# Local transformer on eight cores: the calls of each step written in another order on four engines, and a norm's inverse deviation spread without a diagonal

## The chip, the cores and the metric

The kernel runs on the 8 cores of one Trainium2 chip, all of which run the same program on data of their own. A core has five engines that run side by side, each with its own queue that it works through strictly in order: TensorE (PE, with its weight loads as PEld), VectorE (DVE), ScalarE (ACT), GpSimd (POOL) and SyncE (SP), which issues DMAs. They are held together by semaphores alone. The metric is the device time of the slowest core in microseconds (us).

## What is computed

Four residual blocks follow one another on `x` of 4 x 1024 x 128: full attention, a local transformer, another attention and a feed-forward block with 4-bit quantised values. The change touches the local transformer alone. Cut to what matters, it is:

```python
for i in range(6):                                       # DEPTH
    # attention over windows of 32 positions: 16 heads of 64
    q, k, v = split(shift(x) @ Wqkv[i])
    q, k = l2norm(q) * qs, l2norm(k) * ks
    q = q * cos * scale + rotate_half(q) * sin * scale
    k = k * cos / scale + rotate_half(k) * sin / scale
    x = softmax(mask(q @ k.T * 8)) @ v @ Wo[i] + x
    # feed-forward
    mu, var = mean(shift(x)), variance(shift(x))
    xn = (shift(x) - mu) / sqrt(var + 1e-5) * g + b
    a, gate = split(xn @ W1[i] + b1)
    x = a * gelu(gate) @ W2[i] + b2 + x
```

## The kernel before

`local_layers` runs the six layers. A core holds 1024 positions, cut into 8 tiles of 128 positions (`NT`), so there are 48 tiles (`TILES`), numbered through all layers. The work is a software pipeline: a loop of steps `n`, and in each step every engine calls its functions once, in an order written out by hand at the end of its `body`. In step `n`, tile `n` is projected to queries, keys and values (six chunks of 512 columns, `project(c)` on PE and `read_chunk(c)` on ACT) and its queries (side 0) and keys (side 1) are normalised and rotated; tile `n-1` is transposed and scored; tile `n-2` has its softmax weights transposed and mixed with the values; tile `n-3` is projected out and added. The feed-forward works on chunks of two tiles and takes turns: an even step is a **norm step** (norm of a chunk), the odd step behind it an **mlp step** (its two matmuls). `if on(lag)` leaves a function out where its tile does not exist.

The chain that matters for the change, for one side of one tile:

- DVE `sum_squares(c)` adds up the squares of a chunk (`lt_ss`), DVE `guard(side)` bounds them from below (`lt_ssg`).
- POOL `inverse_norms(side)` raises them to the power -1/2 (`lt_rn`).
- DVE `normalise(side)` multiplies the raw values by it (`lw_qn`).
- Then DVE `rotate_sine(side)` (two instructions, `lt_rot_s`) and POOL `rotate_cosine(side)` (`lw_rot_c`) both start from `lw_qn`; the two are added, for the queries by POOL (`lt_rot_s<-lt_rot_s,lw_rot_c`, called `rotate_queries` after the change), for the keys by DVE `rotate_keys`.

Other names: DVE `less_maximum(f)` (`lt_mx`, `lt_sub`) takes the row maximum off the scores, ACT `exponentials(f)` makes `lt_ex` of them, PE `weight_rows` transposes that, PE `mix(f)` applies it to the values (`lt_pZ`), DVE `scale_mixed(f)` divides by the sum (`lt_z_n`). POOL makes the table of sines and cosines times gains (`lt_tab_g`), and in tiles 1 to 6 of the layers 0 to 4 the low part of the next layer's weights (`lw_w_lo`), from the high part `lw_w_hi` that ACT `high_weights` makes in the same step.

In the norm's part of a norm step, DVE makes `lt_ve`, POOL its power -1/2 (`lt_rs`, 128 x 2), DVE spreads this to two diagonal matrices (line 1678; the buffer is that of `lt_fsq`), and PE multiplies a matrix of ones by them (line 1301), which gives the value of each position in every partition.

The code of the waits that are talked of:

```python
dve.wait_ge(rn_ready, 2 * n + side + 1)       # normalise(side): POOL's power is there
pool.wait_ge(guarded, 2 * n + side + 1)       # inverse_norms(side): DVE's guard is there
pool.wait_ge(qn_ready, 2 * n + side + 1)      # rotate_cosine(side)
pool.wait_ge(w_hi_ready, PIECES * (l + 1) + s)  # low part of the weights: ACT's high_weights
```

## Time and profile before

| what | value |
|---|---|
| time, median of 3 runs | 1818.85 us (1816.51 to 1829.05) |
| profiled execution, span of its slowest core | 1816.4 us |
| spans of the eight cores | 1797.7 to 1816.4 us |
| busy: PE, DVE, ACT, POOL | 77%, 78%, 51%, 47% of the span |
| local transformer, first sum of squares to the last feed-forward sum | 372.5 to 1583.6 us |

The profile is of one execution, and its rows are from the core with the longest span. A share over the whole span mixes the four blocks; what the change is worth is read from the stretch in which the steps of the local transformer run in their steady rhythm, of which 600 to 1500 us is taken. An instruction's duration runs from its start to its end, time in which it is held up at its start or on the way included; "idle before" is the time in which its engine had nothing running ahead of it.

### The profile page before, as it was taken

Reading aid. Unit: us, or ns where it says so; the run is one execution under the profiler, and the core shown is the slowest. Engines: PE = TensorE matmul, PEld = TensorE weight load, DVE = VectorE, ACT = ScalarE, POOL = GpSimd, SP = SyncE. Lnnn points to the kernel's source line nnn. Section 1 sums busy time; section 2 is a strip of 40 time slices with the busy share of each in tenths; the row PEclk is TensorE's granted clock in tenths of the full one; section 3 lists DMA queues with packets and bytes.
Section 4 is the critical chain, followed back from the end, with each engine's and each line's share of the span. In section 5 each row is a group of like instructions: output and inputs, shape, how many; then the busy total and the mean of one; then the engine's idle time right before and its main releaser. Section 6 shows DMA issues by size and latency. Waiting matters only on the chain. (4 is left out here: it accounts for less than half of the span.)

```text
span 1816.4 us, 32244 instructions; the slowest of 8 cores (1797.7 to 1816.4 us)
## 1 busy us (share of the span) xinstructions
PE 1401.6 (77%) x12045; PEld 895.8 (49%) x12045; DVE 1414.5 (78%) x2006; ACT 926.8 (51%) x1583; POOL 851.0 (47%) x479
## 2 busy tenths in 40 slices
PE   6398999757787778877788778777788888648964
PEld 4022222235566666666666666666666666412432
DVE  3476866279999999999999999999999998326625
ACT  3034655435556566665665666556566665211532
POOL 0133330267666666656666666576656655000001
PEclk8557989878989899988998998999999998765985
DMA  1320000233333334323433333333433223110000
GB/s 41 99 58 13 2 2 2 64 84 69 78 87 76 83 80 103 72 59 72 106 74 77 71 81 87 71 82 82 100 74 57 60 65 66 24 34 23 3 1 6
DMA packets 250668, 108.38 MB, mean 60 GB/s; under 512 B 230015, under 2 KB 235727, under 8 KB 250098
## 3 DMA queue, kind: packets, MB, share of 16 engines
q1 hardware_dynamic: 250322, 105.73, 25.7%
q8 instruction: 98, 1.61, 0.4%
q0 software_dynamic: 192, 0.59, 0.1%
q14 instruction: 56, 0.46, 0.1%
HBM read 77.55 MB, written 28.13 MB: 58 GB/s over the span
## 5 line engine op out<-in xcount | busy, mean ns | idle before, releaser
L1507 POOL TENSOR_TENSOR lt_rn<-lt_ssg,lt_mhalf 128x16 f32<-128x16 f32 x96 | 280.3, 2920 | 196.0 <-DVE lt_ssg L1595 196.0
L1513 POOL TENSOR_TENSOR lw_rot_c<-lw_qn,lt_tab_g 128x1024 f32<-128x1024 f32 x96 | 251.2, 2617 | 157.9 <-DVE lw_qn L1602 126.3
L633 DVE TENSOR_REDUCE att_row_max<-att_pM 128x1 f32<-128x512 f32 x352 | 220.4, 662 | 94.4 <-PE att_pM L452 75.0
L1613 DVE TENSOR_TENSOR lt_rot_s<-lw_qn,lt_tab_g 128x512 f32<-128x512 f32 x192 | 275.6, 1476 | 4.4
L563 ACT ACTIVATE att_PT<-att_pS 128x1024 f32<-128x1024 f32 (+3 forms) x192 | 167.5, 915 | 122.1 <-PE att_pS L531 92.7
L452 PE MATMUL att_pM<-att_KS,att_QS 75*128 75x512 bf16 x352 | 159.9, 462 | 74.8 <-DMA att_KS<-att_ones_row 36.2
L1602 DVE TENSOR_TENSOR lw_qn<-lt_raw,lt_rn 128x1024 f32<-128x1024 f32 x96 | 167.3, 1743 | 21.6 <-POOL lt_rn L1507 21.6
L1427 ACT ACTIVATE lt_ex<-lt_sub 128x512 f32<-128x512 f32 x96 | 60.5, 631 | 230.2 <-DVE lt_sub L1663 215.9
L1363 ACT ACTIVATE lt_raw<-lt_pP 128x512 f32<-128x512 f32 x192 | 113.8, 593 | 124.9 <-PE lt_pP L1190 122.8
L1188 PE MATMUL lt_pP<-lw_w_hi,lt_x_hi 128*128 128x512 f32 x288 | 153.8, 534 | 14.5 <-DVE lt_x_lo L1554 9.5
L1247 PE MATMUL lt_pZ<-lw_v_blk,lt_ex_t 128*32 128x128 f32 x3072 | 112.6, 291 | 62.5 <-DVE lt_XF L1572 61.4
L452 PEld LDWEIGHTS att_pM<-att_KS,att_QS 75*128 75x128 bf16 x352 | 36.1, 104 | 221.7 <-DVE att_row_max L633 121.4
L531 PE MATMUL att_pS<-att_QS,att_KS 75*128 75x512 bf16 (+3 forms) x384 | 131.4, 396 | 3.3 <-ACT att_PT L563 3.1
L1365 ACT ACTIVATE lt_sq<-lt_pP 128x512 f32<-128x512 f32 x192 | 114.6, 597 | 36.9 <-DVE lt_ss L1587 36.9
L581 POOL CAST att_shift_parts<-att_shift 16x128 bf16<-16x128 f32 x12 | 3.4, 279 | 276.3 <-DVE att_shift L643 276.3
L1247 PEld LDWEIGHTS lt_pZ<-lw_v_blk,lt_ex_t 128*32 128x32 f32 x3072 | 85.1, 115 | 84.4 <-issue 84.1
L1587 DVE TENSOR_REDUCE lt_ss<-lt_sq 128x8 f32<-128x512 f32 x192 | 123.5, 663 | 4.0 <-ACT lt_sq L1365 3.9
L1529 POOL TENSOR_TENSOR lt_rot_s<-lt_rot_s,lw_rot_c 128x1024 f32<-128x1024 f32 x48 | 124.2, 2588 | 0.0
L1189 PE MATMUL lt_pP<-lw_w_lo,lt_x_hi 128*128 128x512 f32 x288 | 120.9, 420 | 0.0
L1190 PE MATMUL lt_pP<-lw_w_hi,lt_x_lo 128*128 128x512 f32 x288 | 120.8, 420 | 0.0
L1231 PE MATMUL lt_pZ<-lt_z_t,lw_w_o 128*128 128x128 f32 x768 | 119.6, 322 | 0.0
L1231 PEld LDWEIGHTS lt_pZ<-lt_z_t,lw_w_o 128*128 128x128 f32 x768 | 116.9, 240 | 0.1
(282 smaller groups left out, 2952.9 us busy)
## 6 DMA issues: line engine op xcount, KB each, us to landing
lw_v_blk<-lt_v SPq DMA_DIRECT2D x384, 128.0 KB, 3.7
lt_v<-lt_v_sb SPq DMA_DIRECT2D x48, 512.0 KB, 2.8
lw_stage<-l_wqkv SPq DMA_DIRECT2D x30, 256.0 KB
att_QS<-q_parts SPq DMA_DIRECT2D x36, 96.0 KB
lw_w_o<-l_wo SPq DMA_DIRECT2D x6, 512.0 KB, 3.9
att_KS<-k_parts SPq DMA_DIRECT2D x12, 192.0 KB
lw_w<-l_w SPq DMA_DIRECT2D x6, 341.0 KB, 4.1
lw_w<-l_w SPq DMA_DIRECT2D x6, 192.0 KB, 4.3
```

The source lines that it names most:

```text
L452: mm = pe.matmul(pM[at % 2][:, 0:width], QS[:, qb, g, j, qt * P:(qt + 1) * P], KS[:, kg, min(j, KH - 1), kh * CH:kh * CH + width], start=T ...
L531: mm = pe.matmul(pS[h][:, k, c0:CH], KS[:, kg, min(j, KH - 1), i * P:(i + 1) * P], QS[:, qb, g, j, c0:CH], start=True, stop=not causal)
L563: act.activation(PT[:, (2 * i + h) % 4, :, c0:CH], pS[h][:, :, c0:CH], ACT.Exp).then_inc(exps, 1)
L633: dve.tensor_reduce(row_max[:, j * QSLOT + qt, kh:kh + 1], pM[at % 2][:, 0:width], AX.X, ALU.max).then_inc(max_read, 1)
L1188: pe.matmul(pP[c % 2][:, :], x_hi[n % 2][:, :], w_hi[b][:, cols], start=True, stop=False)
L1231: mm = pe.matmul(pZ[:, 0:P], w_o[l % 2][:, h], z_t[:, h], start=(h == 0), stop=(h == HP - 1))
L1247: mm = pe.matmul(pZ[w * WIN:(w + 1) * WIN, h * P:(h + 1) * P], ex_t[:, 4 * f + h, w * WIN:(w + 1) * WIN], v_blk[:, w, 4 * f + h], start=Tr ...
L1507: pool.tensor_tensor(rn[:, side], ssg[:, side], mhalf[:, :].to_broadcast([P, LH]), ALU.pow).then_inc(rn_ready, 1)
L1513: pool.tensor_tensor(rot_c[:, side], qn[:, side], bcast_mid(tab_g[:, 0, side, :], LH), ALU.mult).then_inc(rot_c_ready, 1)
L1529: pool.tensor_tensor(rot_s[:, 0], rot_s[:, 0], rot_c[:, 0], ALU.add).then_inc(rot_q_ready, 1)
L1602: dve.tensor_tensor(qn[:, side], raw[:, side], bcast_last(rn[:, side], LD), ALU.mult).then_inc(qn_ready, 1)
L1613: mm = dve.tensor_tensor(rot_s[:, side, :, 32 * h:32 * h + 32], qn[:, side, :, 32 - 32 * h:64 - 32 * h], bcast_mid(tb, LH), ALU.mult)
```

## The change

Each engine's functions are called in another order, for DVE, PE, ACT and POOL; SP keeps its order. `exponentials(1)` of ACT now runs one step later, for tile `n-2`, behind the first two chunks of the step. On POOL the low weights come third in the step, where they had been last, and the adding of the queries (`rotate_queries`) comes last. `less_maximum` is only renamed to `maximum_of`. The norm's diagonal is gone: PE now loads a column of `rs`, repeated 128 times, as its stationary operand and multiplies the identity by it, twice, and the two DVE instructions and the semaphore `f_diag` are left out. Two buffers change places in the allocation.

```diff
 PE
-                        pe.wait_ge(f_diag, k + 1)
-                        pe.matmul(pF[:, FC:2 * FC], ones[:, :], rs_diag[:, :], start=True, stop=True).then_inc(f_spread, 1)
+                        pe.wait_ge(f_rs, k + 1)
+                        for t in range(FC // P):
+                            mm = pe.matmul(pF[:, FC + t * P:FC + (t + 1) * P], rs[:, t:t + 1].to_broadcast([P, P]), ident[:, :],
+                                           start=True, stop=True)
+                        mm.then_inc(f_spread, 1)
...
                 norm(2)
-                weight_rows()
                 out_project()
                 project(2)
-                qk_rows(0)
+                weight_rows()
                 mlp(0)
                 mix(0)
                 project(3)
+                qk_rows(0)
+                project(4)
+                mlp(1)
+                norm(0)
                 qk_rows(1)
                 mix(1)
-                norm(0)
-                mlp(1)
-                project(4)
                 score(0)
-                mixed_rows()
-                norm(1)
                 mlp(2)
                 project(5)
+                norm(1)
+                mixed_rows()
+                mlp(3)
                 score(1)
-                mlp(3)
 ACT
                 read_chunk(0)
                 read_chunk(1)
+                exponentials(1, 2)
                 offset()
                 copy_weights()
                 read_chunk(2)
-                copy_queries()
                 gates(0)
                 read_chunk(3)
+                copy_queries()
                 copy_keys()
-                squares()
                 gates(1)
                 read_chunk(4)
                 high_weights()
+                gates(2)
+                squares()
                 copy_mixed()
-                gates(2)
-                exponentials(0)
+                exponentials(0, 1)
                 read_chunk(5)
-                exponentials(1)
 POOL
-                    make_table(n)
-                    inverse_norms(0)
-                    rotate_cosine(0)
-                    inverse_norms(1)
...
+                inverse_norms(0)
+                make_table()
+                low_weights()
+                rotate_cosine(0)
+                norm_power()
+                inverse_norms(1)
+                rotate_cosine(1)
+                rotate_queries()
 DVE
-                        for t in range(FC // P):
-                            mm = dve.tensor_scalar(rs_diag[:, t * P:(t + 1) * P], ident[:, :], rs[:, t:t + 1], None, ALU.mult)
-                        mm.then_inc(f_diag, 1)
...
                 norm(2)
+                close_attention()
+                sum_squares(0)
                 denominators()
-                sum_squares(0)
                 sum_squares(1)
+                scale_mixed(0)
+                rotate_keys()
+                mlp(0)
                 guard(0)
-                close_attention()
-                rotate_keys()
+                normalise(0)
+                split_next()
+                mlp(1)
+                rotate_sine(0)
+                scale_mixed(1)
+                mlp(2)
                 sum_squares(2)
-                scale_mixed(0)
-                mlp(0)
-                normalise(0)
-                rotate_sine(0)
                 sum_squares(3)
+                norm(0)
+                maximum_of(0)
+                mlp(3)
                 guard(1)
-                scale_mixed(1)
-                mlp(1)
-                less_maximum(0)
-                split_next()
-                norm(0)
-                mlp(2)
                 normalise(1)
-                norm(1)
-                less_maximum(1)
                 rotate_sine(1)
-                mlp(3)
+                maximum_of(1)
```

How the instructions then stand in the queues is shown at three places. The first is VectorE at the head of a norm step, before the change; `lt_ssg` is the guard, `lw_qn` the normalised side:

```order
L1630 TENSOR_REDUCE lt_dn<-lt_ex 128x16
L1632 RECIPROCAL lt_dinv<-lt_dn 128x16
L1587 TENSOR_REDUCE lt_ss<-lt_sq 128x8 x2
L1595 TENSOR_SCALAR lt_ssg<-lt_ss 128x16
L1572 TENSOR_TENSOR lt_XF<-lt_XA,lt_pZ 64x128 x2
L1623 TENSOR_TENSOR lt_rot_s<-lt_rot_s,lw_rot_c 128x1024
L1587 TENSOR_REDUCE lt_ss<-lt_sq 128x8
L1650 TENSOR_TENSOR lt_z_n<-lt_pZ,lt_dinv 128x512
L1602 TENSOR_TENSOR lw_qn<-lt_raw,lt_rn 128x1024
L1613 TENSOR_TENSOR lt_rot_s<-lw_qn,lt_tab_g 128x16x32 x2
```

And the same stretch of VectorE's queue after the change:

```order
L1586 TENSOR_TENSOR lt_XF<-lt_XA,lt_pZ 64x128 x2
L1601 TENSOR_REDUCE lt_ss<-lt_sq 128x8
L1644 TENSOR_REDUCE lt_dn<-lt_ex 128x16
L1646 RECIPROCAL lt_dinv<-lt_dn 128x16
L1601 TENSOR_REDUCE lt_ss<-lt_sq 128x8
L1664 TENSOR_TENSOR lt_z_n<-lt_pZ,lt_dinv 128x512
L1637 TENSOR_TENSOR lt_rot_s<-lt_rot_s,lw_rot_c 128x1024
L1609 TENSOR_SCALAR lt_ssg<-lt_ss 128x16
L1616 TENSOR_TENSOR lw_qn<-lt_raw,lt_rn 128x1024
```

Between `lt_ssg` and `lw_qn` there stood five instructions before (six in an mlp step); now they are neighbours.

The second place is the rest of that norm step on VectorE, first before the change, where `lt_fsq<-ident,lt_rs` are the two diagonals:

```order
L1595 TENSOR_SCALAR lt_ssg<-lt_ss 128x16
L1650 TENSOR_TENSOR lt_z_n<-lt_pZ,lt_dinv 128x512
L1660 TENSOR_REDUCE lt_mx<-lt_pS 128x8
L1663 TENSOR_TENSOR lt_sub<-lt_pS,lt_mx 128x512
L1552 CAST lt_x_hi<-lt_XA 128x128
L1554 TENSOR_TENSOR lt_x_lo<-lt_XA,lt_x_hi 128x128
L1673 TENSOR_SCALAR lt_ve<-lt_pF 128x2
L1602 TENSOR_TENSOR lw_qn<-lt_raw,lt_rn 128x1024
L1678 TENSOR_SCALAR lt_fsq<-ident,lt_rs 128x128 x2
L1660 TENSOR_REDUCE lt_mx<-lt_pS 128x8
L1663 TENSOR_TENSOR lt_sub<-lt_pS,lt_mx 128x512
L1613 TENSOR_TENSOR lt_rot_s<-lw_qn,lt_tab_g 128x16x32 x2
```

And after the change:

```order
L1601 TENSOR_REDUCE lt_ss<-lt_sq 128x8 x2
L1687 TENSOR_SCALAR lt_ve<-lt_pF 128x2
L1674 TENSOR_REDUCE lt_mx<-lt_pS 128x8
L1677 TENSOR_TENSOR lt_sub<-lt_pS,lt_mx 128x512
L1609 TENSOR_SCALAR lt_ssg<-lt_ss 128x16
L1616 TENSOR_TENSOR lw_qn<-lt_raw,lt_rn 128x1024
L1627 TENSOR_TENSOR lt_rot_s<-lw_qn,lt_tab_g 128x16x32 x2
L1674 TENSOR_REDUCE lt_mx<-lt_pS 128x8
L1677 TENSOR_TENSOR lt_sub<-lt_pS,lt_mx 128x512
```

The diagonals are gone, and the second guard, which had six instructions between itself and its `lw_qn`, also stands directly ahead of it.

The third place is GpSimd in a norm step, before:

```order
L1498 TENSOR_TENSOR lt_tab_g<-lw_rotary,lw_qk_gain 128x256
L1507 TENSOR_TENSOR lt_rn<-lt_ssg,lt_mhalf 128x16
L1513 TENSOR_TENSOR lw_rot_c<-lw_qn,lt_tab_g 128x1024
L1507 TENSOR_TENSOR lt_rn<-lt_ssg,lt_mhalf 128x16
L1524 TENSOR_TENSOR lt_rs<-lt_ve,lt_mhalf 128x2
L1529 TENSOR_TENSOR lt_rot_s<-lt_rot_s,lw_rot_c 128x1024
L1513 TENSOR_TENSOR lw_rot_c<-lw_qn,lt_tab_g 128x1024
L1536 TENSOR_TENSOR lw_w_lo<-lw_stage,lw_w_hi 128x512
```

And after:

```order
L1509 TENSOR_TENSOR lt_rn<-lt_ssg,lt_mhalf 128x16
L1502 TENSOR_TENSOR lt_tab_g<-lw_rotary,lw_qk_gain 128x256
L1541 TENSOR_TENSOR lw_w_lo<-lw_stage,lw_w_hi 128x512
L1517 TENSOR_TENSOR lw_rot_c<-lw_qn,lt_tab_g 128x1024
L1526 TENSOR_TENSOR lt_rs<-lt_ve,lt_mhalf 128x2
L1509 TENSOR_TENSOR lt_rn<-lt_ssg,lt_mhalf 128x16
L1517 TENSOR_TENSOR lw_rot_c<-lw_qn,lt_tab_g 128x1024
L1533 TENSOR_TENSOR lt_rot_s<-lt_rot_s,lw_rot_c 128x1024
```

The table (`lt_tab_g`) moved behind the first power, `lw_w_lo` from the end to the third place, ahead of the first `lw_rot_c`, and the sum for the queries to the end.

## Rows read from the trace of the kernel before

**Rows 1.** The page: span, busy time by engine, VectorE in 40 slices

```profile
span 1816.4 us, 32244 instructions; the slowest of 8 cores (1797.7 to 1816.4 us)
PE 1401.6 (77%) x12045; PEld 895.8 (49%) x12045; DVE 1414.5 (78%) x2006; ACT 926.8 (51%) x1583; POOL 851.0 (47%) x479
DVE  3476866279999999999999999999999998326625
```

**Rows 2.** Busy time of each engine from 600 to 1500 us

```profile
core 3: us, PE busy (x) PEld busy (x) DVE busy (x) ACT busy (x) POOL busy (x), PEclk, DMA share, GB/s
600.00:1500.00 900.00, 724.11 (x7688) 566.31 (x7688) 836.63 (x1085) 544.79 (x996) 572.49 (x264) 0.92 0.35 78
```

**Rows 3.** VectorE's groups, 600 to 1500 us: count, busy us, mean ns, idle before

```profile
L1613 DVE TENSOR_TENSOR lt_rot_s<-lw_qn,lt_tab_g 128x512 f32<-128x512 f32 x148 | 210.2, 1461 | 3.3
L1602 DVE TENSOR_TENSOR lw_qn<-lt_raw,lt_rn 128x1024 f32<-128x1024 f32 x74 | 126.1, 1704 | 9.2 <-POOL lt_rn L1507 9.2
...
L1678 DVE TENSOR_SCALAR lt_fsq<-ident,lt_rs 128x128 f32<-128x128 f32 x36 | 84.4, 2385 | 0.6 <-POOL lt_rs L1524 0.6
L1650 DVE TENSOR_TENSOR lt_z_n<-lt_pZ,lt_dinv 128x512 f32<-128x512 f32 x74 | 51.2, 691 | 19.1 <-PE lt_pZ L1247 18.2 <-issue 0.3
...
L1623 DVE TENSOR_TENSOR lt_rot_s<-lt_rot_s,lw_rot_c 128x1024 f32<-128x1024 f32 x37 | 45.3, 1225 | 1.1
...
L1698 DVE SCALAR_TENSOR_TENSOR lt_hid<-lt_pF,lw_small,lt_gate 128x256 f32<-128x256 f32 (+1 forms) x54 | 25.9, 480 | 8.5 <-ACT lt_gate L1460 7.4
L1572 DVE TENSOR_TENSOR lt_XF<-lt_XA,lt_pZ 64x128 f32<-64x128 f32 x74 | 21.2, 286 | 10.5 <-PE lt_pZ L1231 9.4
```

**Rows 4.** Durations by line, 600 to 1500 us: ns min/median/max

```profile
L1613 DVE TENSOR_TENSOR lt_rot_s<-lw_qn,lt_tab_g x148: 677/693/2876, 603.3 to 1496.2; 128x512 f32<-128x512 f32 x148
L1602 DVE TENSOR_TENSOR lw_qn<-lt_raw,lt_rn x74: 1212/1220/3141, 599.0 to 1494.3; 128x1024 f32<-128x1024 f32 x74
L1623 DVE TENSOR_TENSOR lt_rot_s<-lt_rot_s,lw_rot_c x37: 1224/1225/1227, 611.2 to 1491.8; 128x1024 f32<-128x1024 f32 x37
L1507 POOL TENSOR_TENSOR lt_rn<-lt_ssg,lt_mhalf x74: 2897/2900/2909, 610.7 to 1499.9; 128x16 f32<-128x16 f32 x74
L1498 POOL TENSOR_TENSOR lt_tab_g<-lw_rotary,lw_qk_gain x37: 726/730/735, 606.9 to 1487.5; 128x256 f32<-128x256 f32 x37
L1536 POOL TENSOR_TENSOR lw_w_lo<-lw_stage,lw_w_hi x24: 1257/1492/1727, 604.5 to 1315.8; 128x512 fp32r<-128x512 f32 x24
```

**Rows 5.** VectorE in order of time, one norm step, and a late one

```profile
1003.98 0.17 DVE L1595 TENSOR_SCALAR lt_ssg<-lt_ss 128x16 f32<-128x16 f32 x1
...
1004.80 1.22 DVE L1623 TENSOR_TENSOR lt_rot_s<-lt_rot_s,lw_rot_c 128x1024 f32<-128x1024 f32 x1
...
1007.26 1.22 DVE L1602 TENSOR_TENSOR lw_qn<-lt_raw,lt_rn 128x1024 f32<-128x1024 f32 x1
1008.57 3.48 DVE L1613 TENSOR_TENSOR lt_rot_s<-lw_qn,lt_tab_g 128x512 f32<-128x512 f32 x2
...
1015.87 1.22 DVE L1602 TENSOR_TENSOR lw_qn<-lt_raw,lt_rn 128x1024 f32<-128x1024 f32 x1 [0.54 <-POOL lt_rn L1507]
1017.01 4.69 DVE L1678 TENSOR_SCALAR lt_fsq<-ident,lt_rs 128x128 f32<-128x128 f32 x2
...
1547.28 0.48 DVE L1678 TENSOR_SCALAR lt_fsq<-ident,lt_rs 128x128 f32<-128x128 f32 x2 [0.82 <-POOL lt_rs L1524]
```

**Rows 6.** GpSimd in order of time, the same norm step

```profile
1004.24 2.90 POOL L1507 TENSOR_TENSOR lt_rn<-lt_ssg,lt_mhalf 128x16 f32<-128x16 f32 x1 [2.99 <-DVE lt_ssg L1595]
1008.61 2.89 POOL L1513 TENSOR_TENSOR lw_rot_c<-lw_qn,lt_tab_g 128x1024 f32<-128x1024 f32 x1 [1.48 <-DVE lw_qn L1602]
...
1015.79 0.71 POOL L1524 TENSOR_TENSOR lt_rs<-lt_ve,lt_mhalf 128x2 f32<-128x2 f32 x1
1016.46 2.87 POOL L1529 TENSOR_TENSOR lt_rot_s<-lt_rot_s,lw_rot_c 128x1024 f32<-128x1024 f32 x1
1019.29 2.33 POOL L1513 TENSOR_TENSOR lw_rot_c<-lw_qn,lt_tab_g 128x1024 f32<-128x1024 f32 x1
```

**Rows 7.** ScalarE, the high weights in that step

```profile
1011.36 0.64 ACT L1380 ACTIVATE lw_w_hi<-lw_stage 128x512 fp32r<-128x512 f32 x1
```

**Rows 8.** TensorE, eight transposes of 128x128 in two places

```profile
1000.74 1.03 PE L1195 MATMUL lt_pT<-ident,lt_rot_s 128*128 128x128 f32 x8
...
1022.78 2.15 PE L1195 MATMUL lt_pT<-ident,lt_ex 128*128 128x128 f32 x8
```

More of the change, by code:

```diff
@@ L1063, in local_layers @@
         q_t = sb("q_t", [P, HP, P])
-        sub = sb("sub", [P, LH, 2 * WIN])
         ex = sb("ex", [P, LH, 2 * WIN])
         mx = sb("mx", [P, LH])
+        sub = sb("sub", [P, LH, 2 * WIN])
         dn = sb("dn", [P, LH])
@@ L1076, in local_layers @@
         rs = sb("rs", [P, FC // P])
-        rs_diag = fsq
         ln = sb("ln", [P, FC])
@@ L1100, in local_layers @@
         v_stored, v_loaded = sem("v_stored"), sem("v_loaded")
-        f_mean, f_sq, f_var, f_ve, f_rs, f_diag, f_spread, f_ln, f_xn, f_ag, f_gate, f_hid, f_out, f_added = (
-            sem(f"f_{n}") for n in ("mean", "sq", "var", "ve", "rs", "diag", "spread", "ln", "xn", "ag", "gate", "hid", "out", "added"))
+        f_mean, f_sq, f_var, f_ve, f_rs, f_spread, f_ln, f_xn, f_ag, f_gate, f_hid, f_out, f_added = (
+            sem(f"f_{n}") for n in ("mean", "sq", "var", "ve", "rs", "spread", "ln", "xn", "ag", "gate", "hid", "out", "added"))
         block = ctx.enter_context(nc.Block())
@@ L1417, in copy_keys, with exponentials @@
                         mm.then_inc(qk_evac, 1)
-                def exponentials(f):
-                    if not on(1):
+                def exponentials(f, lag):
+                    if not on(lag):
                         return
-                    m = n - 1
+                    m = n - lag
                     act.wait_ge(sub_ready, 2 * m + f + 1)
@@ L1489, in _, with make_table, inverse_norms @@
             pool.tensor_copy(mask[:, :, :], stage[:, :].rearrange("p (t n) -> p t n", n=2 * WIN)).then_inc(consts_made, 1)
-            def make_table(n):
-                l, s, _ = tile(n)
-                pool.wait_ge(gain_loaded, 16 * (l + 1))
-                pool.wait_ge(rot_s_ready, 2 * n)
-                pool.wait_ge(rot_c_ready, 2 * n)
-                pool.tensor_tensor(tab_g[:, :, :, :], rotary[:, :, s], qk_gain[:, :, :, :], ALU.mult).then_inc(tab_made, 1)
-            def body(n, on, norm_chunk, mlp_chunk):
-                if on(0):
-                    l, s, c0 = tile(n)
-                    def inverse_norms(side):
+            def body(n, on, norm_chunk, mlp_chunk):
+                l, s, c0 = tile(n)
+                def make_table():
+                    if on(0):
+                        pool.wait_ge(gain_loaded, 16 * (l + 1))
+                        pool.wait_ge(rot_s_ready, 2 * n)
+                        pool.wait_ge(rot_c_ready, 2 * n)
+                        pool.tensor_tensor(tab_g[:, :, :, :], rotary[:, :, s], qk_gain[:, :, :, :], ALU.mult).then_inc(tab_made, 1)
+                def inverse_norms(side):
+                    if on(0):
                         pool.wait_ge(guarded, 2 * n + side + 1)
@@ L1507, in inverse_norms, with rotate_cosine @@
                         pool.tensor_tensor(rn[:, side], ssg[:, side], mhalf[:, :].to_broadcast([P, LH]), ALU.pow).then_inc(rn_ready, 1)
-                    def rotate_cosine(side):
+                def rotate_cosine(side):
+                    if on(0):
                         pool.wait_ge(tab_made, n + 1)
@@ L1514, in rotate_cosine, with norm_power, rotate_queries, low_weights @@
                                            ALU.mult).then_inc(rot_c_ready, 1)
-                    make_table(n)
-                    inverse_norms(0)
-                    rotate_cosine(0)
-                    inverse_norms(1)
-                if norm_chunk is not None:
-                    k = norm_chunk
-                    pool.wait_ge(f_ve, k + 1)
-                    pool.wait_ge(f_diag, k)
-                    pool.tensor_tensor(rs[:, :], ve[:, :], mhalf[:, :].to_broadcast([P, FC // P]), ALU.pow).then_inc(f_rs, 1)
-                if on(0):
-                    pool.wait_ge(rot_s_ready, 2 * n + 1)
-                    pool.wait_ge(rot_c_ready, 2 * n + 1)
-                    pool.tensor_tensor(rot_s[:, 0], rot_s[:, 0], rot_c[:, 0], ALU.add).then_inc(rot_q_ready, 1)
-                    rotate_cosine(1)
-                    if 1 <= s <= PIECES and l + 1 < DEPTH:
+                def norm_power():
+                    if norm_chunk is not None:
+                        k = norm_chunk
+                        pool.wait_ge(f_ve, k + 1)
+                        pool.wait_ge(f_spread, k)
+                        pool.tensor_tensor(rs[:, :], ve[:, :], mhalf[:, :].to_broadcast([P, FC // P]), ALU.pow).then_inc(f_rs, 1)
+                def rotate_queries():
+                    if on(0):
+                        pool.wait_ge(rot_s_ready, 2 * n + 1)
+                        pool.wait_ge(rot_c_ready, 2 * n + 1)
+                        pool.tensor_tensor(rot_s[:, 0], rot_s[:, 0], rot_c[:, 0], ALU.add).then_inc(rot_q_ready, 1)
+                def low_weights():
+                    if on(0) and 1 <= s <= PIECES and l + 1 < DEPTH:
                         cols = slice((s - 1) * CH, s * CH)
```

5 lines of the change are left out of this document (1 added, 4 removed).

## The prediction

> **What bounds the kernel now.** I read the page first: over the whole span no engine is busy more than 78%, but VectorE's row of slices stands at 9 through the middle [rows 1]. So I took the steady part of the local transformer, 600 to 1500 us, by itself: VectorE is busy 836.63 us of 900, TensorE 724.11, GpSimd 572.49, ScalarE 544.79 [rows 2]. In that stretch the addition of the rotated keys, which comes once per tile, is there 37 times [rows 3], so a tile takes 900 / 37 = 24.3 us, of which VectorE is busy 22.6 and idle 1.7; TensorE has 19.6 us of work per tile, GpSimd 15.5, ScalarE 14.7. VectorE sets the rhythm.
>
> The next thing to see is that VectorE's busy time is not all work. The multiplication by sines takes 677 ns at best and 1461 ns on average, the normalising 1212 at best and 1704 on average [rows 3, 4]. The diagonal takes 2385 ns in the steady part and 0.48 us for both halves late in the stage, when GpSimd does nothing beside it [rows 3, 5]. The timeline says why: at 1008.57 the two sine instructions start, at 1008.61 GpSimd's cosine product; GpSimd takes 2.89 us, 0.56 over its best, and VectorE 3.48 for the two [rows 4 to 6]. VectorE's first half goes first, then GpSimd's whole instruction, then the second half. At 1017.01 the two diagonals wait through one GpSimd instruction each [rows 5, 6]. So instructions of VectorE that read SBUF twice, and the copy-like diagonal, take turns with GpSimd's elementwise ones, a whole instruction at a time. Per tile this holds VectorE up by 148 x (1461 - 677) ns = 116 us for the sines, 74 x (1704 - 1212) = 36 us for the normalising and 84.4 - 36 x 0.24 = 76 us for the diagonals, 228 us / 37 = 6.2 us. Useful work is then 22.6 - 6.2 = 16.4 us, and the order of the calls is worth more than any instruction.
>
> Here a rule bears on the power. At 1004.80 VectorE adds the keys, two SBUF inputs, while GpSimd's power runs from 1004.24 to 1007.14; it takes 1.22 us, and its longest of all 37 is 1227 ns [rows 4 to 6]. The power holds nobody up. The Trainium skill, page "SBUF — State Buffer", section "Who interferes with whom", says that a VectorE instruction with two SBUF inputs contends with a GpSimd instruction that reads SBUF, and that the first one holds the pair of ports for its whole length. Applied to the power this would charge the keys' addition up to 7.14 - 4.80 = 2.3 us a tile before, which the new order would give back, and the result would be 2.3 x 48 = 112 us lower than mine. For the products the trace agrees with the rule, for the power it does not, so nothing is given back.
>
> **The change, per tile, on VectorE.**
>
> *The diagonals go.* They cost 84.4 us / 37 = 2.3 us per tile [rows 3], held up or not. On TensorE, two weight loads and two products of 128 columns stand for one load and 256 columns. No row shows a repeated column as weights; the nearest is a transpose, eight in 1.03 to 2.15 us [rows 8]. That bounds the addition to between nothing and 1 us per norm chunk, on an engine with 4.7 us of slack per tile. I take nothing.
>
> *Two waits come.* `guard` now stands directly ahead of `normalise`, on both sides, and between them lies GpSimd's power, 2897 to 2909 ns without exception [rows 4]. From the end of the guard (1003.98 + 0.17) to the normalising (1007.26) it is 3.1 us [rows 5]; before, five or six instructions filled this, and only 9.2 us / 37 = 0.25 us per tile was waited [rows 3]. In-order VectorE can fill neither wait with anything. What is queued behind: the whole rest of the step. 2 x 3.1 - 0.25 = +6.0 us.
>
> *The normalising.* Its present hold-up of 36 / 37 = 1.0 us goes, since GpSimd has nothing else ready just before the power ends. But the table, which was made in a gap, is now queued right behind the first power: 0.73 us [rows 4], started at once, some 0.1 us ahead of VectorE. +0.6, with 0 if VectorE comes first. Net -0.4 us.
>
> *The sines.* Now 116 / 37 = 3.1 us held up per tile. After, `rotate_sine(1)` and the second cosine product are both released by the same `normalise(1)`, as `rotate_sine(0)` is today: 3.48 - 2 x 0.69 = 2.1 us. For `rotate_sine(0)` there are two kinds of tile. In 18 of 48 (first and last of a layer, and the last layer) GpSimd goes straight to the cosine product: 2.1 us again. In the other 30 it first wants the low weights, which wait for ScalarE's high weights; these came some 7 us behind the guard and took 0.64 (1011.36 against 1003.98) [rows 7], and `normalise(0)` will end 3.1 + 0.6 + 1.2 = 4.9 us behind its guard, which itself comes some 2 us later in the step than now, so about when they are ready. The low weights (1.26 us) then fall on the sines, or the sines have passed: 0 to 2.1, I take 1.3. Mean (18 x 2.1 + 30 x 1.3) / 48 = 1.6. Together 3.7 against 3.1: +0.6 us.
>
> *Waits for TensorE and ScalarE.* Today 1.7 - 0.25 = 1.45 us per tile, mostly `scale_mixed` (19.1 us) and the addition to the residual (10.5 us) [rows 3]. The 6 us of new waiting let TensorE and ScalarE get ahead, but the second exponential is now the first thing that follows the last VectorE call of a step, and TensorE, idle until then, may run as slowly as it does today behind its wait for the diagonals, where eight transposes took 2.15 us instead of 1.03 [rows 8]. Bounds 0 and twice today's 1.45; I take half of today's, -0.7 us.
>
> Sum: -2.3 + 6.0 - 0.4 + 0.6 - 0.7 = +3.2 us per tile, 27.5 us instead of 24.3. With 48 tiles that is +154 us; filling and draining I leave as they are, within 3 us. The profiled span would be 1816.4 + 154 = 1970 us. The median of the runs shown, 1818.85, stands 2.5 us over that span, so the forecast is **1973 us**, 8% slower. Less than 1% is about what a measurement of this kernel can't tell from no change.
>
> The low bound of the terms: no idle for other engines (-0.7), the sines clear of GpSimd in the 30 tiles (1.3 x 30 / 48 = -0.8), the table missed (-0.6): +1.1 us, 1872. The high bound: other idle of 2.9 (+2.2), the sines fully held up (+0.5), and in norm steps the second power late by 1.5 us behind low weights, cosine product and norm power (+0.7): +6.6 us, 2136. All of the latter together is unlikely; half of the excess gives 1973 + 82 = 2055.
>
> **Rivals.**
>
> *Faster: the hold-ups vanish.* If VectorE's products pass ahead of GpSimd everywhere, a tile costs 16.4 - 0.2 of work, 6.2 of waiting and 0.7 idle, 23.1 us, -1.2 x 48 = -58: 1761 us. It decides at the second sine: as soon as that is held up by 1.2 us or more, it is lost. For it: GpSimd stands waiting for ScalarE at the first sine. Against it: the second sine has the very releaser that costs 3.48 us in the row at 1008.57 [rows 5].
>
> *No change.* Only the second sine is held up, and no engine is waited for but GpSimd's power: 16.2 + 6.2 + 2.1 = 24.5, +0.2 x 48: 1828 us. It needs three of my terms to be zero at once.
>
> *Much slower: GpSimd's chain becomes the path.* Low weights wait for ScalarE; first cosine product (2.5), norm power (0.7) and second power (2.9) are queued behind. If ScalarE's high weights, behind the copies of keys and two gates, come 3 us later than I think, each of the 30 tiles with weights pays up to that: +3 x 30 = 90, 2063 us. Against it: VectorE has some 6 us of work between the two waits.
>
> That the edit with the identity does nothing alone, and that TensorE binds, I discard: 19.6 us per tile is far under 27.5.
>
> **Chances.** The forecast's mechanism 0.79 (1870 to 2055), much slower 0.06, no change 0.05, faster 0.10. The range 1865 to 2050 leaves out the faster cases and most of the much slower one. Faster by over 1%: 0.10; within 1%: 0.05; slower: 0.85.
>
> **What the profile after would show.** VectorE's busy time in the stage falls while its idle time rises to 6 us or more per tile, nearly all of it before the normalising and released by the power, 96 times and about 3 us each; a busy share near 75%. Sines: side 1 held up once per tile by about 2.1 us, a mean near 1150 to 1250 ns instead of 1461. The normalising's mean near 1400 to 1500 ns, with a minimum still at 1212. TensorE's clock and busy share lower, the wait on the diagonals gone. I would be wrong if the waits for the power are short (something I take for adjacent is not), or if VectorE's time without them fell by more than the 2.3 us of the diagonals and a few tenths.

## The result, and the profile after

The changed kernel takes 1984.8 us, median of 4 runs (1976.3 to 1991.2), against 1821.0 us for the kernel before (1816.5 to 1829.1): a ratio of 1.090, 95% interval 1.086 to 1.094. The forecast was 1973 us, the range 1865 to 2050. All times here are medians of the ordinary executions; in a slower state, which e1_guards_early below met twice and f1_sine_late once, the cores of one die show a lower clock and the time is 1 to 3% longer, and these three are left out.

The page of the kernel after: the span, the busy times, and VectorE in 40 slices.

```profile
span 1980.8 us, 32268 instructions; the slowest of 8 cores (1960.0 to 1980.8 us)
PE 1436.2 (73%) x12093; PEld 919.0 (46%) x12093; DVE 1293.3 (65%) x1958; ACT 935.7 (47%) x1583; POOL 862.9 (44%) x479
...
DVE  3567772577677767777677767777677677525615
```

TensorE, ScalarE and GpSimd are busy as long as before, within 35 us. VectorE is busy 121 us less and the kernel is 164 us longer; its slices, which stood at 9 [rows 1], stand at 6 and 7. So VectorE has less to do and stands still more. The stretch from 600 to 1640 us holds 37 tiles, as 600 to 1500 did before:

```profile
core 3: us, PE busy (x) PEld busy (x) DVE busy (x) ACT busy (x) POOL busy (x), PEclk, DMA share, GB/s
600.00:1640.00 1040.00, 759.14 (x7801) 590.36 (x7799) 748.82 (x1058) 559.19 (x1007) 590.29 (x265) 0.86 0.32 68
```

From the first to the last addition of rotated keys in the stretch it is 1006.8 us for 36 tiles, 27.97 us each; before it was 880.6 us for 36, 24.46 each. That is +3.5 us per tile. VectorE's groups, with count, busy us, mean ns and idle before:

```profile
L1627 DVE TENSOR_TENSOR lt_rot_s<-lw_qn,lt_tab_g 128x512 f32<-128x512 f32 x148 | 195.1, 1359 | 3.4
L1616 DVE TENSOR_TENSOR lw_qn<-lt_raw,lt_rn 128x1024 f32<-128x1024 f32 x75 | 110.9, 1478 | 230.6 <-POOL lt_rn L1509 230.6
...
L1664 DVE TENSOR_TENSOR lt_z_n<-lt_pZ,lt_dinv 128x512 f32<-128x512 f32 x74 | 50.7, 685 | 44.7 <-PE lt_pZ L1246 44.7
...
L1568 DVE TENSOR_TENSOR lt_x_lo<-lt_XA,lt_x_hi 128x128 fp32r<-128x128 f32 x37 | 37.0, 999 | 1.3
```

Line 1616 is the normalising, 1627 the sines, 1664 `scale_mixed`, 1568 the second instruction of `split_next`. The normalising, which had waited 9.2 us for the power in the stretch [rows 3], waits 230.6 us, 75 times. In order of time on VectorE, an mlp step whose tile has no low weights:

```profile
1001.25 0.16 DVE L1609 TENSOR_SCALAR lt_ssg<-lt_ss 128x16 f32<-128x16 f32 x1
1004.42 1.74 DVE L1616 TENSOR_TENSOR lw_qn<-lt_raw,lt_rn 128x1024 f32<-128x1024 f32 x1 [3.01 <-POOL lt_rn L1509]
...
1006.33 2.46 DVE L1568 TENSOR_TENSOR lt_x_lo<-lt_XA,lt_x_hi 128x128 fp32r<-128x128 f32 x1
...
1009.10 1.28 DVE L1627 TENSOR_TENSOR lt_rot_s<-lw_qn,lt_tab_g 128x512 f32<-128x512 f32 x2
...
1015.75 0.17 DVE L1609 TENSOR_SCALAR lt_ssg<-lt_ss 128x16 f32<-128x16 f32 x1
1018.94 1.23 DVE L1616 TENSOR_TENSOR lw_qn<-lt_raw,lt_rn 128x1024 f32<-128x1024 f32 x1 [3.01 <-POOL lt_rn L1509]
1020.26 3.44 DVE L1627 TENSOR_TENSOR lt_rot_s<-lw_qn,lt_tab_g 128x512 f32<-128x512 f32 x2
```

And GpSimd in the same step:

```profile
1001.49 2.90 POOL L1509 TENSOR_TENSOR lt_rn<-lt_ssg,lt_mhalf 128x16 f32<-128x16 f32 x1 [6.82 <-DVE lt_ssg L1609]
1004.36 0.72 POOL L1502 TENSOR_TENSOR lt_tab_g<-lw_rotary,lw_qk_gain 128x256 f32<-128x256 f32 x1
1006.29 2.35 POOL L1517 TENSOR_TENSOR lw_rot_c<-lw_qn,lt_tab_g 128x1024 f32<-128x1024 f32 x1 [1.22 <-DVE lw_qn L1616]
1016.01 2.90 POOL L1509 TENSOR_TENSOR lt_rn<-lt_ssg,lt_mhalf 128x16 f32<-128x16 f32 x1 [7.37 <-DVE lt_ssg L1609]
1020.30 2.85 POOL L1517 TENSOR_TENSOR lw_rot_c<-lw_qn,lt_tab_g 128x1024 f32<-128x1024 f32 x1 [1.39 <-issue]
```

One sees both waits of 3.01 us, each between a guard and its normalising, with nothing in them on VectorE. Before the change the same 3.1 us were filled [rows 5]. There are also three instructions that take turns with GpSimd: the normalising at 1004.42, 0.5 us longer behind the table; the difference of `split_next` at 1006.33, 2.46 us instead of 0.29 behind the first cosine product; the second sines at 1020.26, 3.44 us for two behind the second.

### The profile page after: what moved, and what is told of

Same layout as the page of the kernel before. It is cut to its first block and busy times, and to the rows that moved or that the text cites. A ratio compares the mean times of both kernels' runs of the same rounds, so it can differ in the third digit from the quotient of the medians.

```text
span 1980.8 us, 32268 instructions; the slowest of 8 cores (1960.0 to 1980.8 us)
## 1 busy us (share of the span) xinstructions
PE 1436.2 (73%) x12093; PEld 919.0 (46%) x12093; DVE 1293.3 (65%) x1958; ACT 935.7 (47%) x1583; POOL 862.9 (44%) x479
## 3 DMA queue, kind: packets, MB, share of 16 engines
q8 instruction: 98, 1.61, 0.4%
## 5 line engine op out<-in xcount | busy, mean ns | idle before, releaser
L1616 DVE TENSOR_TENSOR lw_qn<-lt_raw,lt_rn 128x1024 f32<-128x1024 f32 x96 | 142.3, 1482 | 294.9 <-POOL lt_rn L1509 294.9
L1517 POOL TENSOR_TENSOR lw_rot_c<-lw_qn,lt_tab_g 128x1024 f32<-128x1024 f32 x96 | 257.2, 2679 | 89.6 <-issue 77.1
L1194 PE MATMUL lt_pT<-ident,lt_ex 128*128 128x128 f32 x384 | 77.9, 340 | 251.0 <-ACT lt_ex L1429 251.0
L1627 DVE TENSOR_TENSOR lt_rot_s<-lw_qn,lt_tab_g 128x512 f32<-128x512 f32 x192 | 251.2, 1349 | 4.4
L1194 PEld LDWEIGHTS lt_pT<-ident,lt_ex 128*128 128x128 f32 x384 | 56.4, 173 | 267.0 <-issue 260.9
L1246 PE MATMUL lt_pZ<-lw_v_blk,lt_ex_t 128*32 128x128 f32 x3072 | 141.7, 343 | 0.0
L1533 POOL TENSOR_TENSOR lt_rot_s<-lt_rot_s,lw_rot_c 128x1024 f32<-128x1024 f32 x48 | 133.9, 2790 | 0.0
L1417 ACT ACTIVATE lw_k_t<-lt_pT 64x512 f32<-64x512 f32 x192 | 113.6, 592 | 32.6 <-PE lt_pT L1194 30.3
L1246 PEld LDWEIGHTS lt_pZ<-lw_v_blk,lt_ex_t 128*32 128x32 f32 x3072 | 104.4, 138 | 35.7 <-issue 29.4
```

Source lines behind the costliest of these rows:

```text
L1194: mm = pe.transpose(pT[bank][:, k * P:(k + 1) * P], src(k), ident[:, :])
L1246: mm = pe.matmul(pZ[w * WIN:(w + 1) * WIN, h * P:(h + 1) * P], ex_t[:, 4 * f + h, w * WIN:(w + 1) * WIN], v_blk[:, w, 4 * f + h], start=Tr ...
L1517: pool.tensor_tensor(rot_c[:, side], qn[:, side], bcast_mid(tab_g[:, 0, side, :], LH), ALU.mult).then_inc(rot_c_ready, 1)
L1533: pool.tensor_tensor(rot_s[:, 0], rot_s[:, 0], rot_c[:, 0], ALU.add).then_inc(rot_q_ready, 1)
L1616: dve.tensor_tensor(qn[:, side], raw[:, side], bcast_last(rn[:, side], LD), ALU.mult).then_inc(qn_ready, 1)
L1627: mm = dve.tensor_tensor(rot_s[:, side, :, 32 * h:32 * h + 32], qn[:, side, :, 32 - 32 * h:64 - 32 * h], bcast_mid(tb, LH), ALU.mult)
```

## The experiments

All times are medians; the ratio is that of runs on one chip, with its 95% interval, to the kernel before, which took 1815.6, 1819.7 and 1816.7 us in the three groups of runs (1821.0 in that of the changed kernel); a few us between kernels of different groups are noise. Periods per tile are worked out as above, from the first to the last addition of keys in the stretch.

| kernel | time, us | ratio to before | us per tile |
|---|---|---|---|
| before | 1816 to 1821 | 1 | 24.46 |
| changed | 1984.8 | 1.090 (1.086 to 1.094) | 27.97 |
| e1_guards_early | 1854.5 | 1.023 (1.019 to 1.027) | 25.42 |
| e2_guards_late | 2117.2 | 1.166 (1.163 to 1.170) | 31.20 |
| e3_no_diagonal | 1739.4 | 0.958 (0.955 to 0.962) | 22.63 |
| e4_dve_of_before | 1963.7 | 1.082 (1.079 to 1.086) | 28.22 |
| e5_pe_act_new | 1793.8 | 0.986 (0.982 to 0.989) | 23.86 |
| e6_low_weights_last | 2028.8 | 1.118 (1.113 to 1.122) | 29.08 |
| f1_sine_late | 1762.3 | 0.969 (0.965 to 0.972) | 23.38 |
| f2_sine_same_step | 1672.7 | 0.920 (0.917 to 0.923) | 21.23 |
| f4_close_early | 1651.3 | 0.907 (0.903 to 0.911) | 20.82 |
| f3_sine_late_mixed_early | 1629.7 | 0.897 (0.894 to 0.901) | 20.51 |

### The two guards, from both sides

```diff
--- changed kernel
+++ e1_guards_early (VectorE)
                 sum_squares(1)
+                guard(0)
                 scale_mixed(0)
                 rotate_keys()
                 mlp(0)
-                guard(0)
                 normalise(0)
...
                 sum_squares(3)
+                guard(1)
                 norm(0)
                 maximum_of(0)
                 mlp(3)
-                guard(1)
                 normalise(1)
```

> The changed kernel with its two guards called earlier on VectorE and nothing else moved: guard(0) directly behind sum_squares(1), guard(1) directly behind sum_squares(3). Theory (the added time is the two waits for GpSimd's power): between guard(0) and normalise(0) now lie scale_mixed, the keys and in mlp steps one feed-forward call, 1.8 to 2.2 us of the 3.0, and between guard(1) and normalise(1) 1.4 to 2.4 us; 3.8 us per tile are hidden, 48 x 3.8 = 182 us: about 1800 us, and the wait of the normalising for the power falls from 6.2 to 2.5 us per tile. Rival (the other reorderings made it slower, the waits only show it): less than 60 us gained, and the idle time turns up ahead of other VectorE instructions.

Measured: 1854.5 us, 130 us less than the changed kernel, more than twice the rival's 60 and less than the theory's 182. The waits of VectorE from 600 to 1500 us:

```profile
DVE lw_qn L1616 <- POOL lt_rn L1509: 87.4, 54, 4.2
DVE lt_hid L1706 <- ACT lt_gate L1462: 43.3, 34, 3.3
...
DVE lt_ve L1687 <- PE lt_pF L1296: 11.7, 8, 1.6
```

The wait for the power fell from 6.2 to 87.4 / 35.5 = 2.5 us per tile, just as expected. Two thirds of what is left, 57 of the 87.4 us, lies in the 18 norm steps, where GpSimd's norm power stands ahead of the second power and the normalising waits up to 4.2 us. Nearly a third of the 182 us was not gained: 43.3 us / 35.5 = 1.2 us per tile is now waited for ScalarE's gates, which nobody had to wait for while VectorE stood at the guards (3.4 us in the whole stretch of the changed kernel, 600 to 1640 us), and 0.3 us for the norm's variance.

```diff
--- before
+++ e2_guards_late (VectorE)
                 sum_squares(1)
-                guard(0)
                 close_attention()
...
                 mlp(0)
+                guard(0)
                 normalise(0)
...
                 sum_squares(3)
-                guard(1)
                 scale_mixed(1)
...
                 mlp(2)
+                guard(1)
                 normalise(1)
```

> The kernel before with its two guards called directly ahead of normalise(0) and normalise(1), and nothing else moved. Theory: this alone makes the loss and more, since the diagonals and their hold-up stay: two waits of 3.1 us less the 0.25 already there, 5.9 us per tile, +285 us: about 2100 us (2050 to 2120 as hold-ups shift). Rival (PE's and ACT's order carries the loss): under 1900 us.

Measured: 2117.2 us, +302 us; the period rises by 6.7 us. VectorE's normalising, 600 to 1500 us:

```profile
L1602 DVE TENSOR_TENSOR lw_qn<-lt_raw,lt_rn 128x1024 f32<-128x1024 f32 x58 | 101.4, 1749 | 174.8 <-POOL lt_rn L1507 174.8
```

That is 174.8 us / 29 = 6.0 us per tile instead of 0.25. Two calls moved, and nothing else, cost more than the whole change did. With e1 this shows the two adjacent guards as the cause of the largest term. Beside them all the rest of the change, the diagonal included, is a gain: the changed kernel is 132 us faster than e2. Without them it is not: e1 is 115 us slower than e3 below, which has the new norm and none of the new orders.

### The diagonal alone

The kernel before with the changed norm (PE's two products with a repeated column, no `norm(1)` on VectorE), every other call in its old place.

> The kernel before with the norm's diagonal replaced by the two products with a repeated column, and no call moved. Theory (a hold-up is passed on): VectorE goes on to the last maximum, 1.3 us, and then its second sine meets the same two GpSimd instructions that had held the diagonals; of the 4.6 us per norm step it keeps 1.0 to 1.5 us, 24 x 1.25 = 30 us: about 1790 us (1770 to 1805), and the mean of the sines rises. Rival (the time of the diagonals is simply saved): 24 x 4.6 = 110 us, about 1710 us.

Measured: 1739.4 us, -76 us, between the theory's range and the rival's 1710. The sines, 600 to 1500 us, and the second sines of a norm step:

```profile
L1615 DVE TENSOR_TENSOR lt_rot_s<-lw_qn,lt_tab_g 128x512 f32<-128x512 f32 x152 | 272.0, 1830 | 3.4
...
1026.44 4.33 DVE L1615 TENSOR_TENSOR lt_rot_s<-lw_qn,lt_tab_g 128x512 f32<-128x512 f32 x2
```

A part of the hold-up is passed on, as the theory has it: the mean sine rises from 1461 to 1830 ns, 4 x 0.37 = 1.5 us per tile, and the pair at 1026.44 takes 4.33 us instead of 1.28. But 1.8 us per tile are kept, more than the 0.6 expected: 2.3 from the diagonals less 1.5 would leave 0.8. The other 1.0 us is nearly all idle time. Up to 1460 us, just before this kernel's last keys are rotated, VectorE is busy 827.4 of 860 us, so it is idle 32.6 us in 38 tiles, 0.9 per tile against 1.7 before. TensorE's wait for the diagonals, 63.4 us in the stretch before, is gone too; that this is why VectorE idles less is likely, and no run shows it by itself. What is settled is the sign and the size: this half of the change is worth 4% by itself, and the whole change loses 9% in spite of it.

### Which engine's order

```diff
--- changed kernel
+++ e4_dve_of_before: VectorE's calls as before, without norm(1)
--- e4_dve_of_before
+++ e5_pe_act_new (GpSimd)
-                inverse_norms(0)
                 make_table()
-                low_weights()
+                inverse_norms(0)
                 rotate_cosine(0)
-                norm_power()
                 inverse_norms(1)
+                norm_power()
+                rotate_queries()
                 rotate_cosine(1)
-                rotate_queries()
+                low_weights()
```

> The changed kernel with VectorE's calls in the order of before (the diagonal stays away); PE, ACT and GpSimd keep the new order. Theory (VectorE's order is the loss): the wait behind the first guard goes; in norm steps GpSimd's norm power now stands ahead of the second power and waits for VectorE's late norm(0), so there the second normalising waits some 3.5 us, 1.8 us per tile on average; with a little gained from the diagonals, 1800 to 1870 us. Rival (the order on PE, ACT and GpSimd is the loss): over 1930 us.

Measured: 1963.7 us, the rival's side. With its guards back in their old places the kernel is hardly faster than the changed one. My theory as it was put for this run, that VectorE's order is the loss, fell: the loss needs no guard next to its normalising if GpSimd's order is the new one. What it spends is in these rows, GpSimd's low weights and VectorE's first instruction of `split_next`, 600 to 1500 us, and one place in order of time:

```profile
L1541 POOL TENSOR_TENSOR lw_w_lo<-lw_stage,lw_w_hi 128x512 fp32r<-128x512 f32 x24 | 30.8, 1281 | 186.8 <-ACT lw_w_hi L1382 186.8
...
L1566 DVE CAST lt_x_hi<-lt_XA 128x128 fp32r<-128x128 f32 x32 | 55.2, 1724 | 0.0
...
617.47 1.27 POOL L1541 TENSOR_TENSOR lw_w_lo<-lw_stage,lw_w_hi 128x512 fp32r<-128x512 f32 x1 [7.79 <-ACT lw_w_hi L1382]
618.70 2.35 POOL L1517 TENSOR_TENSOR lw_rot_c<-lw_qn,lt_tab_g 128x1024 f32<-128x1024 f32 x1
...
618.74 2.40 DVE L1566 CAST lt_x_hi<-lt_XA 128x128 fp32r<-128x128 f32 x1
...
623.94 1.22 DVE L1616 TENSOR_TENSOR lw_qn<-lt_raw,lt_rn 128x1024 f32<-128x1024 f32 x1 [2.09 <-POOL lt_rn L1509]
```

GpSimd stands 7.8 us in the step (186.8 us in the stretch) for ScalarE's high weights, and behind that wait are queued the first cosine product and the second power. VectorE's copy is held up through the cosine product, 2.40 us instead of 0.22, and then VectorE waits 2.09 us for the late second power.

The wait for the power is 83.9 us in the stretch, 2.6 per tile, and the low weights are the smaller part of it. The 12 mlp steps with low weights have 25 us, up to 2.09 each; the four without have none. The 16 norm steps have 59 us, 3.7 each, with low weights or without, as here without:

```profile
1042.75 0.70 POOL L1526 TENSOR_TENSOR lt_rs<-lt_ve,lt_mhalf 128x2 f32<-128x2 f32 x1 [5.40 <-DVE lt_ve L1687]
1043.42 2.90 POOL L1509 TENSOR_TENSOR lt_rn<-lt_ssg,lt_mhalf 128x16 f32<-128x16 f32 x1
...
1046.36 1.23 DVE L1616 TENSOR_TENSOR lw_qn<-lt_raw,lt_rn 128x1024 f32<-128x1024 f32 x1 [3.68 <-POOL lt_rn L1509]
```

The norm power, called ahead of the second power, waits for `lt_ve`, which VectorE in its old order makes late. This term the theory had (3.5 us, 1.8 per tile); what it lacked are the low weights, 0.8 us of waiting and 1.3 of the held-up copy per tile against e5 below, and the price of PE's and ACT's order. The forecast's rival of the long GpSimd chain is what happens here, in a kernel in which VectorE comes early enough to meet it. Which of GpSimd's moved calls costs what is read from these rows; no run moves one of them alone in e4.

> The changed kernel with VectorE and GpSimd in the order of before, PE and ACT in the new one, no diagonal; to be set beside e3_no_diagonal (1739 us), from which it differs by PE's and ACT's order alone. Theory (PE's and ACT's order costs little by itself): up to 1780 us. Rival (the run with VectorE's old order took 1964 us because PE and ACT come too late with scores and mixed values): 1850 us or more, with VectorE idle ahead of maxima, mixed values and sines as it was there (3.4 us per tile).

Measured: 1793.8 us. Against e3 (1739.4) it shows PE's and ACT's order (and the place of two buffers): +54 us; the theory allowed 40 and the rival wanted 110, so neither holds. Against e4 it shows GpSimd's order under VectorE's old one: 170 us. The waits of VectorE, 600 to 1400 us:

```profile
DVE lt_mx L1674 <- PE lt_pS L1266: 45.9, 46, 1.9
DVE lt_rot_s L1627 <- PE lt_pT L1194: 26.2, 22, 1.5
```

Scores and key transposes come 45.9 + 26.2 us late in 33.5 tiles, 2.2 us per tile. `qk_rows(0)` now stands behind `project(3)`, `qk_rows(1)` behind `project(4)` and the norm; that this is the reason follows from the order and was not run by itself.

```diff
--- changed kernel
+++ e6_low_weights_last (GpSimd)
                 make_table()
-                low_weights()
                 rotate_cosine(0)
...
                 rotate_queries()
+                low_weights()
```

> The changed kernel with the low weights called last on GpSimd, as before the change; nothing else moved. Theory (the waits for the power are the loss): the waits stay at 6.2 us per tile, only hold-ups move between the splitting of the tile and the sines: 1955 to 2000 us against 1985. Rival (GpSimd's wait for ScalarE's high weights, 24 in the stretch, is what makes the step long): 1930 us or less.

Measured: 2028.8 us, 44 us more than the changed kernel; neither side expected a loss of that size. VectorE's difference of `split_next` in the stretch from 600 to 1400 us:

```profile
L1568 DVE TENSOR_TENSOR lt_x_lo<-lt_XA,lt_x_hi 128x128 fp32r<-128x128 f32 x27 | 64.6, 2394 | 0.9
```

It is 2394 ns on average against 999 on average in the changed kernel: 1.4 us per tile more, and the period is 1.1 us longer. In the changed kernel GpSimd's wait for ScalarE does VectorE a service: in all 24 tiles with low weights of its stretch the cosine product starts only when `split_next` has passed, whose difference then takes 0.29 us. The same wait costs e4 dearly. What a call's place is worth depends on where the other engine is.

### An order that serves both

f1 to f4 take the norm without a diagonal, PE's and ACT's order of before, and on GpSimd: power 0, table, cosine 0, power 1, norm power, cosine 1, query sum, low weights. VectorE's order is new; this is f3's, with what differs in the others behind it.

```diff
--- before
+++ f3_sine_late_mixed_early (VectorE)
+                norm(2)
+                sum_squares(0)
+                sum_squares(1)
+                guard(0)
+                close_attention()
+                rotate_sine(1, 1)     # of the tile before
+                rotate_keys()
+                denominators()
+                scale_mixed(0)
+                mlp(0)
+                normalise(0)
+                sum_squares(2)
+                sum_squares(3)
+                guard(1)
+                scale_mixed(1)
+                mlp(1)
+                rotate_sine(0)
+                split_next()
+                norm(0)
+                mlp(2)
+                normalise(1)
+                less_maximum(0)
+                less_maximum(1)
+                mlp(3)
```

f1 has close_attention behind the keys, scale_mixed(0) and mlp(0) behind guard(1), scale_mixed(1) and mlp(1) behind split_next, and mlp(2) behind less_maximum(0). f2 has the second sines of the same tile at the end of the step, and begins with norm(2), denominators, the sums of squares, guard(0), close_attention, the keys; f4 is f2 with the sums and guard(0) ahead of close_attention and the denominators.

> A new order for VectorE and GpSimd, with PE and ACT as before and no diagonal. GpSimd: power 0, table, cosine 0, power 1, norm power, cosine 1, query sum, low weights. VectorE: while a power runs it does what reads SBUF twice (sines, keys), while a product of GpSimd runs it does what reads once or reads PSUM (sums of squares, maxima, mixed values); the second sine is called one step later, behind guard(0). Theory (VectorE's step is 16.2 us of work plus hold-ups plus waits for the power, and both can be taken away by order alone): 1 to 2 us of hold-ups and about 2 us of idle remain, 19.5 to 21.5 us per tile, near what TensorE needs (19.6): 1640 to 1700 us. Rival (the hold-ups only move, as in the kernel without the diagonal, where the mean sine rose to 1830 ns): over 1730 us.

> As the former, but the second sine stays in its own step, at its end, behind both maxima, where GpSimd is in its query sum. Theory: one hold-up of up to 2.4 us per tile is back: 22 to 23 us per tile, 1700 to 1760 us. Rival (the place of the second sine does not matter): the same time as the former within 10 us.

Measured: 1762.3 and 1672.7 us. f1's time is on its rival's side (over 1730), but not for the rival's reason, since the hold-ups are gone, as the theory said; f2 was better than its own theory, and the two stand in the wrong order. The sines of f1 and of f2, 600 to 1400 us:

```profile
L1628 DVE TENSOR_TENSOR lt_rot_s<-lw_qn,lt_tab_g 128x512 f32<-128x512 f32 x136 | 88.0, 688 | 0.3 <-issue 0.3
```

```profile
L1627 DVE TENSOR_TENSOR lt_rot_s<-lw_qn,lt_tab_g 128x512 f32<-128x512 f32 x150 | 177.3, 1220 | 0.6
```

In f1 no sine is held up any more, 688 ns on average. But VectorE and TensorE wait for one another, here in the same stretch:

```profile
DVE lt_ve L1688 <- PE lt_pF L1296: 70.0, 17, 4.5
...
PE lt_pZ L1246 <- DVE lt_z_n L1665: 102.7, 34, 3.3
```

TensorE stands 3.0 us per tile before `mix(1)` for `scale_mixed(0)`, which I had put behind guard(1) to fill a hold-up; behind it in TensorE's queue are the norm's matmuls, for which VectorE then waits 4.1 us in every norm step (70.0 us, 17 times).

> f1_sine_late (1763 us) with scale_mixed(0) and mlp(0) moved ahead of normalise(0), and close_attention directly behind guard(0). There the hold-ups were gone (sines 688 ns on average) but TensorE stood 3.0 us before mix(1) for scale_mixed(0), which VectorE called behind guard(1), and norm, squares and variance came late in turn. Theory (the order of calls has to serve both: no hold-ups, and what TensorE waits for early): the 102.7 us of that wait in the stretch go, the sines stay under 800 ns, 19.5 to 20.5 us per tile: 1600 to 1650 us. Rival (the late sine itself, through the keys, sets the length): within 30 us of 1763.

> f2_sine_same_step (1673 us) with the sums of squares, guard(0) and close_attention ahead of the denominators. There TensorE waits up to 2.9 us before mix(0) for close_attention (51 us in the stretch). Theory: VectorE, 94% busy with 2.2 us of hold-ups of the sines per tile, still sets the rhythm, so a shorter wait of TensorE changes little: 1655 to 1680 us. Rival (TensorE's wait is on the path): 1640 us or less.

Measured: 1629.7 and 1651.3 us. In f3 the first wait of TensorE fell from 102.7 to 30.4 us and the sines stay free. It also calls scale_mixed(1), mlp(1) and mlp(2) earlier than f1, so the 133 us are the worth of all these moves together:

```profile
L1628 DVE TENSOR_TENSOR lt_rot_s<-lw_qn,lt_tab_g 128x512 f32<-128x512 f32 x148 | 95.1, 682 | 1.1
...
PE lt_pZ L1246 <- DVE lt_z_n L1665: 30.4, 38, 1.6
...
600.00:1400.00 800.00, 703.09 (x7992) 551.07 (x7992) 662.80 (x1076) 553.14 (x1010) 554.13 (x262) 0.96 0.38 89
```

The last 48 us of this stretch are the emptying of the pipeline; from 600 to 1350 us VectorE is busy 642.4 us (86%) and TensorE 670.2 us (89%). The period is 20.5 us. This kernel is 10.3% faster than before and 18% faster than the changed one, with the same instructions as the changed one in another order. f4 lies just under its theory's 1655, above the rival's 1640: the sums, guard(0) and `close_attention` ahead of the denominators were worth 21 us, and TensorE's wait for `close_attention` fell from 51.1 to 19.8 us, so that wait was probably in part on the path.

## Why the prediction was right, and where it was not

The sum forecast +3.2 us per tile, +154 us in the span; measured were +3.5 us and 1980.8 - 1816.4 = 164 us. By its terms:

- **The diagonals, -2.3.** Gone, as said. The products with a repeated column cost TensorE no more than the one before: it is busy with them 11.5 us in the stretch's 19 norm steps, 0.6 us each, against 17.1 us in 18, 0.95 us each. e3 shows what this half is worth alone, -76 us.
- **The two waits, +6.0.** 230.6 us / 37 = 6.2, less 0.25: +6.0. e2 gives the same by the opposite way (6.0 per tile), and e1 takes 3.7 of it back. Right in place, size and cause.
- **The normalising, -0.4.** 75 x (1478 - 1212) ns = 20 us, 0.5 per tile, from 1.0: -0.5. The table does run into it, by 0.5 us.
- **The sines, +0.6.** The sum was right to 0.3, the place in part wrong. The second sines are held up in every tile as said, 3.44 us for two instead of 1.29. In the 13 tiles of the stretch without low weights, for which I took 2.1 us at the first sines, the first cosine product meets in 12 not them but the difference of `split_next`, which stands ahead of them: 2.46 us instead of 0.29. In the 24 tiles with low weights, for which I took 1.3, the first sines are held up 0.8 us on average: 1.1 in 14 of them, nothing in 9, 3.3 in one. Over the stretch the mean sine is 1359 instead of 1461 ns, -0.4 us per tile, and the mean difference 999 instead of 293, +0.7. Together +0.3. My text named only the sines; that `split_next` lies between was in the order that I showed.
- **Waits for TensorE and ScalarE, -0.7.** This term failed. VectorE's idle time that the power did not cause is 1040 - 748.8 - 230.6 = 60.6 us, 1.6 per tile against 1.45: +0.2, so the term is 0.9 us or 43 us too low. The argument that six more idle microseconds would let TensorE get ahead fails at `mix(0)`, for which VectorE waits in every step: it can't start before ScalarE's second exponential, and that waits for VectorE's last call of the step before, however much time there was earlier. 44.7 us are waited there, 1.2 per tile; and TensorE, coming from a gap of 5.5 us, takes nearly twice as long for it. I had named both as a danger and still taken half of today's idle time, with no row behind the half:

```profile
1025.95 1.09 PE L1194 MATMUL lt_pT<-ident,lt_ex 128*128 128x128 f32 x4 [5.48 <-ACT lt_ex L1429]
1026.97 1.94 PE L1246 MATMUL lt_pZ<-lw_v_blk,lt_ex_t 128*32 128x128 f32 x32
```

The 1.94 us are `mix(0)`; the 32 matmuls of `mix(1)`, which are of the same form, took 1.08 us at 1003.32, when TensorE had been at work.

With the measured terms the sum is -2.3 + 6.0 - 0.5 + 0.3 + 0.2 = +3.7 us per tile, against 3.5 measured.

Of the rivals, "faster" was lost where it was said to be decided: the second sines are held up, 3.44 us for two at 1020.26. The long GpSimd chain did not bind in the changed kernel, since VectorE stood at its guards meanwhile; it did in e4, and in the norm steps of e1. What the text said about the profile after came true but for the sines' mean, 1359 ns instead of 1150 to 1250, and VectorE's share, 72% instead of near 75. The range for the sines did not fit its own sum either: 3.7 us of hold-ups in four sines would be 677 + 925 = 1600 ns. The Trainium skill, page "SBUF — State Buffer", section "Who interferes with whom", says that a VectorE instruction with two SBUF inputs contends with a GpSimd instruction that reads SBUF. For the products the traces agree (3.44 us for two sines instead of 1.29). For the power they do not where it runs first: the addition of the keys beside it took at most 1227 ns in every run in which the two meet, so there was nothing to give back, as the prediction had it.

A thing the prediction did not see at all: the new orders on PE, ACT and GpSimd are a loss as well once VectorE is in its old order (e5: +54 us, e4: +170 more). In the changed kernel little of this shows, as VectorE stands in the two waits meanwhile; with the guards early, in e1, part of it does: of 182 us only 130 came back.

## What to carry to other kernels

Between an instruction that hands work to another engine and the one that needs the result, an in-order queue must have other work of that length: look for such pairs as neighbours before anything else, since each costs its whole latency in every turn. Where two engines take turns at a resource, put next to each other in time the calls that don't meet: while GpSimd runs a product, let VectorE reduce or read PSUM, and while GpSimd computes a power, let VectorE do what reads two operands from SBUF. And check each moved call against the engine that waits for it: f1 had no sine held up any more and still took 133 us longer than f3, which makes several calls earlier.
